# Norms of heads in a delta-rule decoder layer: head selector stationary in column tiles, reciprocals spread by a 0/1 matrix

## The diff under test

The squares become the moving operand. The stationary one is the head selector, padded with zeros to 32 columns so that keys take columns 0 to 15 and queries 16 to 31, and the four token tiles of 128 write partitions 0 to 31, 32 to 63, 64 to 95 and 96 to 127 of one bank, with keys and queries accumulated. The reciprocals then have heads on partitions, and one matmul for each half of 128 columns with a 0/1 matrix as stationary operand spreads them to features. ScalarE's expanded copies are dropped. VectorE builds the two constant matrices at the start of the stage.

```diff
--- before.py
+++ after.py
@@ -444,20 +444,20 @@
 
 
 
-    (squared, summed, rooted, beta_rooted, guarded, inverted, spread, turned, rb_ready, k_scaled, v_scaled, q_scaled) = (
+    (k_squared, q_squared, summed, rooted, beta_rooted, guarded, inverted, spread, rb_ready, k_scaled, v_scaled, q_scaled, drawn) = (
         sem("sc_" + n) for n in (
-            "squared", "summed", "rooted", "beta_rooted", "guarded", "inverted", "spread", "turned", "rb_ready",
-            "k_scaled", "v_scaled", "q_scaled"))
-    w["spent"] = [squared, summed, rooted, beta_rooted, guarded, inverted, spread, turned, rb_ready, k_scaled, q_scaled]
+            "k_squared", "q_squared", "summed", "rooted", "beta_rooted", "guarded", "inverted", "spread", "rb_ready",
+            "k_scaled", "v_scaled", "q_scaled", "drawn"))
+    w["spent"] = [k_squared, q_squared, summed, rooted, beta_rooted, guarded, inverted, spread, rb_ready, k_scaled, q_scaled]
     CW = CH * B
-    NN = 2 * TILES * H
     with ExitStack() as ctx:
         def mem(name, shape):
             return [ctx.enter_context(nc.sbuf_tensor(f"sc_{name}{i}", shape, F32)) for i in range(2)]
 
         sq = mem("sq", [P, 2, CW])
-        norm = mem("norm", [P, NN])
-        rexp = mem("rexp", [P, NN, HD])
+        norm = mem("norm", [P, P])
+        head_of = ctx.enter_context(nc.sbuf_tensor("sc_head_of", [P, 2, 2 * H], F32))
+        lanes_of = ctx.enter_context(nc.sbuf_tensor("sc_lanes_of", [P, TILES, 2, H, HD], F32))
         rb = mem("rb", [P, CW])
         ps_n = [ctx.enter_context(nc.psum_tensor(f"sc_ps_n{i}", [P, 512], F32)) for i in range(2)]
         ps_r = [ctx.enter_context(nc.psum_tensor(f"sc_ps_r{i}", [P, 2, CW], F32)) for i in range(2)]
@@ -489,49 +489,47 @@
             def squares(x, j):
                 if not isinstance(x, int) or x >= 2:
                     act.wait_ge(summed, x - 1)
-                nc.scalar.activation(sq[j][:, 0, :], chunk(kT, x), ACT.Square)
-                nc.scalar.activation(sq[j][:, 1, :], chunk(qT, x), ACT.Square).then_inc(squared, 1)
+                nc.scalar.activation(sq[j][:, 0, :], chunk(kT, x), ACT.Square).then_inc(k_squared, 1)
+                nc.scalar.activation(sq[j][:, 1, :], chunk(qT, x), ACT.Square).then_inc(q_squared, 1)
                 nc.scalar.activation(chunk(bT, x), chunk(bT, x), ACT.Sqrt).then_inc(beta_rooted, 1)
 
             def group(c, j):
                 act.wait_ge(summed, c + 1)
-                nc.scalar.activation(norm[j][:], ps_n[j][:, 0:NN], ACT.Sqrt).then_inc(rooted, 1)
+                if not isinstance(c, int) or c >= 2:
+                    act.wait_ge(spread, c - 1)
+                nc.scalar.activation(norm[j][:], ps_n[j][:, 0:P], ACT.Sqrt).then_inc(rooted, 1)
                 if not final(c):
                     squares(c + 1, 1 - j)
-                act.wait_ge(inverted, c + 1)
-                if not isinstance(c, int) or c >= 2:
-                    act.wait_ge(turned, c - 1)
-                nc.scalar.activation(rexp[j][:], norm[j][:].unsqueeze(2).to_broadcast([P, NN, HD]), ACT.Identity
-                                     ).then_inc(spread, 1)
             squares(0, 0)
             all_groups(act, group)
 
         @block.tensor
         def _(pe):
             def add_squares(x, j):
-                pe.wait_ge(squared, x + 1)
+                pe.wait_ge(k_squared, x + 1)
+                pe.wait_ge(q_squared, x + 1)
                 if not isinstance(x, int) or x >= 2:
                     pe.wait_ge(rooted, x - 1)
                 for i in range(2):
                     for n in range(TILES):
-                        o = (i * TILES + n) * H
-                        last = nc.tensor.matmul(ps_n[j][:, o:o + H], sq[j][:, i, n * P:(n + 1) * P], w["headsel"][:],
-                                                start=True, stop=True)
+                        last = nc.tensor.matmul(ps_n[j][32 * n:32 * n + 32, 0:P], head_of[:, i, :],
+                                                sq[j][:, i, n * P:(n + 1) * P], start=(i == 0), stop=(i == 1))
                 last.then_inc(summed, 1)
 
             def group(c, j):
                 if not final(c):
                     add_squares(c + 1, 1 - j)
-                pe.wait_ge(spread, c + 1)
+                pe.wait_ge(inverted, c + 1)
                 if not isinstance(c, int) or c >= 2:
                     pe.wait_ge(rb_ready, c - 1)
                     pe.wait_ge(q_scaled, c - 1)
                 for i in range(2):
                     for n in range(TILES):
-                        o = (i * TILES + n) * H
-                        last = nc.tensor.transpose(ps_r[j][:, i, n * P:(n + 1) * P],
-                                                   rexp[j][:, o:o + H, :].rearrange("p h d -> p (h d)"), w["ident"][:])
-                last.then_inc(turned, 1)
+                        last = nc.tensor.matmul(ps_r[j][:, i, n * P:(n + 1) * P],
+                                                lanes_of[:, n, i, :, :].rearrange("p h d -> p (h d)"), norm[j][:],
+                                                start=True, stop=True)
+                last.then_inc(spread, 1)
+            pe.wait_ge(drawn, 4)
             add_squares(0, 0)
             all_groups(pe, group)
 
@@ -558,7 +556,7 @@
 
             def scale(c, j):
                 dve.wait_ge(beta_rooted, c + 1)
-                dve.wait_ge(turned, c + 1)
+                dve.wait_ge(spread, c + 1)
                 dve.wait_ge(v_scaled, free2(c))
                 nc.vector.tensor_tensor(rb[j][:], ps_r[j][:, 0, :], chunk(bT, c), ALU.mult).then_inc(rb_ready, 1)
                 dve.wait_ge(rb_ready, c + 1)
@@ -569,6 +567,12 @@
                 invert(c, j)
                 if not first(c):
                     scale(c - 1, 1 - j)
+            nc.vector.tensor_copy(lanes_of[:].rearrange("p n i h d -> p (n i h) d"),
+                                  w["ident"][:].unsqueeze(2).to_broadcast([P, P, HD])).then_inc(drawn, 1)
+            nc.vector.memset(head_of[:], 0.0).then_inc(drawn, 1)
+            dve.wait_ge(drawn, 2)
+            for i in range(2):
+                nc.vector.tensor_copy(head_of[:, i, i * H:(i + 1) * H], w["headsel"][:]).then_inc(drawn, 1)
             all_groups(dve, group)
             scale(NCH - 1, 1)
 
```

## The program it belongs to

```python
k = k.reshape(Bx, Lx, H, HD)          # H = 16 heads, HD = 8
q = q.reshape(Bx, Lx, H, HD)
v = jax.nn.silu(v.reshape(Bx, Lx, H, HD))
knorm = jnp.linalg.norm(k, axis=-1, keepdims=True)
qnorm = jnp.linalg.norm(q, axis=-1, keepdims=True)
k = k / (knorm + EPS)
v = v / (knorm + EPS)
q = q / (qnorm + EPS)
o = _delta_rule(q, k, v, beta)
```

## Baseline

| What | Value |
|---|---|
| time, median of 3 | 1186.04 us (1183.43 to 1187.36) |
| profiled execution | 1181.0 us, its span 1179.3 us |
| busy share: TensorE, VectorE, ScalarE, GpSimd | 68%, 70%, 41%, 48% |
| first square of the scaling stage starts | 104.95 us |
| last issue of SyncE in the stage starts | 174.08 us |
| DMA over the whole span | 108.00 MB, 92 GB/s |

### Profiler output for the unedited kernel

How to read it: one execution, slowest core, us unless ns; L and a number is a source line. 1 busy time by engine, 2 the same in 40 slices (tenths; PEclk the granted TensorE clock), 3 DMA queues, 4 the chain that set the end, 5 groups by cost and what they waited for, 6 DMA issues and landing times. The chain is left out here.

```text
span 1179.3 us, 19220 instructions
## 1 busy us (share of the span) xinstructions
PE 806.0 (68%) x5756; PEld 626.4 (53%) x5756; DVE 825.6 (70%) x2123; ACT 485.7 (41%) x932; POOL 564.2 (48%) x674
## 2 busy tenths in 40 slices
PE   3763904667676757999988288878888507999900
PEld 2323901333334645777766067666667406999900
DVE  1893819999993665888886468898887505656557
ACT  1873504544443333444443155444443104666500
POOL 1000325666563456777876431344444652666621
PEclk9885555887887558999999589898888557999955
DMA  4535992776730125543330500000000012232142
GB/s 112 192 144 72 331 354 100 209 186 152 194 93 22 43 46 116 90 98 86 71 71 1 154 1 2 1 20 20 20 20 20 26 48 55 67 83 73 52 139 75
DMA packets 83669, 108.00 MB, mean 92 GB/s; under 512 B 18497, under 2 KB 51060, under 8 KB 81409
## 3 DMA queue, kind: packets, MB, share of 16 engines
q1 hardware_dynamic: 65024, 77.73, 25.3%
q0 software_dynamic: 6992, 26.92, 5.9%
q10 hardware_dynamic: 11568, 2.31, 1.6%
HBM read 73.60 MB, written 34.24 MB: 91 GB/s over the span
## 5 line engine op out<-in xcount | busy, mean ns | idle before, releaser
L1239 POOL TENSOR_TENSOR xa_hid_lo<-xa_hid,xa_hid_hi 128x512 fp32r<-128x512 f32 x96 | 134.6, 1417 | 51.1 <-ACT xa_hid_hi L1169 50.9
L1169 ACT ACTIVATE xa_hid_hi<-xa_hid 128x512 fp32r<-128x512 f32 x128 | 79.9, 632 | 116.5 <-DVE xa_hid L1206 115.8
L710 POOL TENSOR_TENSOR qs<-state,qrep 128x512 f32<-128x512 f32 x64 | 80.5, 1268 | 66.0 <-PE ps_o L764 40.2
L1206 DVE SCALAR_TENSOR_TENSOR xa_hid<-xa_ps_h,xa_gates 128x512 f32<-128x512 f32 x128 | 85.3, 685 | 35.9 <-PE xa_ps_h L1114 28.2
L775 PE MATMUL ps_g<-wsel,esel 128*16 128x512 f32 x64 | 43.2, 764 | 93.6 <-POOL wsel L718 93.4
L2015 POOL DMA_INDIRECT mixed_scr<-mo_y,mo_where x78 | 76.8, 985 | 42.2 <-POOL mo_where L2012 30.3
L764 PE MATMUL ps_o<-qs,ident 128*128 128x256 f32 x256 | 86.0, 495 | 0.0
L764 PEld LDWEIGHTS ps_o<-qs,ident 128*128 128x128 f32 x256 | 60.4, 248 | 45.7 <-issue 33.9
L668 ACT ACTIVATE state<-ps_state 128x256 f32<-128x256 f32 x128 | 42.2, 381 | 92.1 <-DVE ps_work L734 90.5
L2093 ACT ACTIVATE mo_gel<-mo_ps_h,mo_b 128x256 f32<-128x256 f32 x156 | 61.7, 475 | 39.4 <-PE mo_ps_h L2047 39.3
L2056 PE MATMUL mo_ps_y<-bT,mo_gel 128*128 x624 | 75.9, 275 | 0.0
(11 more groups left out here) (282 smaller groups left out, 2384.6 us busy)
## 6 DMA issues: line engine op xcount, KB each, us to landing
slots_scr<-empty_rows POOLq DMA_DIRECT2D x17, 1056.0 KB, 5.8
krep<-k_scr SPq DMA_DIRECT2D x64, 256.0 KB, 4.8
qrep<-q_scr SPq DMA_DIRECT2D x64, 256.0 KB, 7.5
xa_gates<-gate_scr SPq DMA_DIRECT2D x8, 2048.0 KB, 14.8
mo_rows<-slots_scr SPq DMA_DIRECT2D x39, 132.0 KB, 2.2
mo_mixed<-mixed_scr SPq DMA_DIRECT2D x8, 512.0 KB, 3.9
xs<-in_x_dram SPq DMA_DIRECT2D x8, 256.0 KB, 3.1
k_scr<-kT SPq DMA_DIRECT2D x8, 256.0 KB, 9.2
```

The lines of the kernel that those rows point to most:

```text
L710: nc.gpsimd.tensor_tensor(qs[hc % 2][:, :, t % HC, :], kept[t % 2][:], qrep[c % 2][:, :, t % CH, :], ALU.mult).then_inc(qs_made, 1)
L1169: nc.scalar.activation(hid_hi[m % NS][:], hid[m % NB][:], ACT.Identity).then_inc(high, 1)
L1206: nc.vector.scalar_tensor_tensor(out=hid[m % NB][:], in0=ps_h[m % NB][:], scalar=0.0, in1=gates[j][:, m // XC, :], op0=ALU.max, op1=ALU.mu ...
L1239: nc.gpsimd.tensor_tensor(hid_lo[m % NS][:], hid[m % NB][:], hid_hi[m % NS][:].bitcast(F32), ALU.subtract).then_inc(low_pool, 1)
```

## A guess before measuring

The prediction took full DMA engines to bound the stage's end; some 3 us gained in two rounds ahead of the first load would move it by 2 us in the likeliest case, giving 1184 us, range 1180 to 1189.

## On the chip

Change in run time: -0.53%.

| | before | changed |
|---|---|---|
| time, median beside each other | 1186.04 us | 1178.0 us |
| ratio | | 0.9947, 95% interval 0.9926 to 0.9967 |
| profiled execution, its span | 1181.0 us, 1179.3 us | 1179.54 us, 1177.8 us |
| the same comparison on a second occasion | 1183.53 us | 1179.39 us, ratio 0.9966, 0.9943 to 0.9988 |

The kernel became faster by 8.0 us on the first occasion and by 4.1 us on the second. The single profiled executions differ by 1.5 us only: that of the kernel before, at 1181.0 us, is shorter than each of the five timed on the first occasion (1183.43 to 1187.36). So what the change did is read in its stage.

What follows compares the result with a forecast made beforehand.

Steps and rivals of the forecast that it cites:

- What bounds the stage: Scaling stage, about 70 of 1179 us: its end is set by full DMA engines (1.04 in 134 to 144), not TensorE.
- TensorE's sums: Sums of squares in a round: 16 records with small weights take 0.9 us in place of 3.5 if column tiles overlap.
- the strongest rival: Column tiles run one after another: round 7.0 us, first load 3.4 us later, 1189.5 us; slower by over 0.3% given 0.11.
- The first sums come 2.6 us sooner less one, and the two rounds ahead of the first load gain some 3 us: Start of the scaling stage: ScalarE's table load and root give back about one of 2.6 us; two rounds gain some 3.
- The end of the stage moves by at most that, 2 us in the likeliest case: End of the scaling stage: DMA bytes stay, so it moves by at most the some 3 us gained ahead, likeliest 2.
- The rounds matter only through the moment at which the first replicated load may start: Rounds of the scaling stage: most of what they gain after the first replicated load may start is off the path.
- The spread: Spreading matmuls in a round: 16 records with full weights in place of 8, about 3.5 us in place of 1.95.

## Review

### Why the prediction was wrong

The prediction was 1184 us with a range of 1180 to 1189, most likely no measurable change; measured were 1178.0 against 1186.04 us, and 1179.39 against 1183.53 us on a second occasion. The main cause of the gain is that the scaling stage ends when its full DMA engines have done some 55 us of work, and the change starts that work sooner and fills the engines faster: from its first square the next stage began after 66.09 us in place of 70.42, 4.33 us sooner (65.21 in a second trace). Moments in the stage are counted below from its first square; the first write is its first DMA of empty rows, and the first load the first of SyncE's replicated loads.

- **What bounds the stage: right.** It was read from SyncE's unbroken issuing and the DMA share of 1.04. With the 9.73 MB of empty rows that GpSimd writes in the stage moved out of it, the stretch from the first replicated load to the next stage fell from 48.88 to 30.06 us.
- **TensorE's sums: right in kind and nearly in size.** Forecast were 0.9 us with overlapping column tiles; the trace shows 1.08 at the clock of 0.50 and 0.64 at 1.00. That the tiles would run one after another, with rounds of 7.0 us, was the strongest rival, and didn't come. The page "TensorE: Matmul & The Clock Gate" of the Trainium skill, Part 3 on row and column tiling, says that matmuls at different tiles of the array run concurrently, with a measured 2.38 times for three column tiles; the runs fit that, with 3.0 times for four (1.95 us without tiles, 0.64 with them, at the high clock). As the weight loads fell with the tiles too, from 1.87 to 0.38 us, they don't show the overlap by itself.
- **The first sums come 2.6 us sooner less one, and the two rounds ahead of the first load gain some 3 us: right.** The first sums took 1.08 us in place of 3.60, and their root came 3.00 us after the first square in place of 4.84. The first load started at 17.21 us in place of 20.46, 3.25 us sooner (16.44 in the second trace). With the sums done without column tiles the first write came at 14.48 us, no sooner than the 13.78 of the kernel before; so without the tiles the dropped copies bring no head start.
- **"The end of the stage moves by at most that, 2 us in the likeliest case": wrong.** This is the term that was mis-sized: it measured 4.33 us. The prediction took 3 us as a ceiling and a third off it without a reason. But what the full engines were given sooner they ended sooner: 3.25 us came ahead of the first load, and none of it was lost behind it, where another 1.08 came. With the first write put back to 13.66 us by a doubled first spread, and all later rounds as short as in the change, the next stage began at 69.30 us and the time was 0.9996 of the kernel before (0.9984 to 1.0009).
- **"The rounds matter only through the moment at which the first replicated load may start": wrong.** With that load put back to 20.58 us, by issuing the loads one round later, and the rest as in the change, the next stage still began at 65.42 us and the time was 0.9971 of the kernel before; stores and empty rows fed the engines meanwhile (0.88 busy). What counts is how soon the engines are full, over all queues. With the old pace of the rounds behind an unchanged first round the stretch from the first write to the first load was 7.11 us at 0.67 busy in place of 5.77 at 0.81, and the next stage began at 69.14 us. So a head start of 2.3 us came to 1.28 us at the stage's end with rounds of about the old pace (0.43 us slower up to the first load), and the short rounds without a head start to 1.12, while both together gave 4.33.
- **TensorE's clock was taken as it was.** The spread was priced at 3.5 us, at the pace of the old rounds; it takes 2.05 in most rounds, since the clock rose to 1.00. A round is 4.17 us, VectorE's length, where 4.4 was forecast. In the first trace this is a small part of the miss, as the first spread, the one that counts most, still ran at 3.79; in the second the clock rose inside it (3.02 us), and the first write came at 10.68 us in place of 11.44. The price of the strongest rival, 1189.5 us with rounds of 7.0, rested on the low clock too: without column tiles, with 16 records of full weights in both products, the rounds still took 4.17 us, since the clock rose, and the time was 1181.0 us, 0.9974 of the kernel before.
- **The range.** It was centred on 2 us below one median of the kernel before. That median moved by 2.5 us between occasions (1186.04 and 1183.53), as much as the forecast effect. On the second occasion the changed kernel's 1179.39 is still just outside.

What stays open: 3.7 of the 8.0 us of the first occasion are not found in the stage (8.0 less 4.33). The moment at which the stage starts doesn't explain them, as it lay at 103.75 us in one trace of the changed kernel and at 105.42 in the other (104.95 before). The traces past the stage show less gain and not more: the first matmul of the cross-attention came 5.8 us sooner (431.3 in place of 437.1 us of the span), the last copy of its result 1.9 us sooner (644.1 in place of 646.0), so 3.9 us were lost in a stage whose code is the same, at a mean granted clock of 0.95 in place of 0.97. It took 208.9 us in the one trace before, 212.8 and 213.3 in the two of the changed kernel, and 209.3 to 214.6 in the others; whether its earlier start does that, or it is scatter, isn't shown. So it is in part luck that the 4.1 us of the second occasion equal the 4.33 of the stage.

The medians don't rank the kernels as the stage does, either: with the next stage at 69.30 us the time was 0.9996 of the kernel before, with it at 69.14 and 69.75 (old pace of the rounds, no column tiles) 0.9971 and 0.9974, where the stage alone would give 0.9989 and 0.9994, just inside the intervals that reach 0.9992 and 0.9995. The account above rests on the marks in the stage, one trace for each kernel but the changed one, whose two traces differ by 0.88 us. The stretch from the first load to the next stage, full in every kernel, took 48.8 to 49.9 us with short rounds and 50.0 and 50.6 with long ones; whether the pace does that, or it is scatter, wasn't separated. The gain of the dropped copies alone wasn't tried.

### What to carry to other kernels

Where a stage ends on full DMA engines, look for the moment at which they become full, over all queues, not for the engine that is busiest. Latency taken off ahead of the first transfer came back whole here where the following rounds fed the engines without long gaps (2.2 us of it moved the end by 3.2), and by about half where they didn't (2.3 us moved it by 1.28). A faster steady round counts only while it still fills gaps. A queue that issues without a pause may only be waiting for room, and bytes of another queue that nobody waits for yet are then worth moving: with the nine writes of empty rows issued in the next stage instead, the stage ended about 19 us sooner (47.26 in place of 66.09), and a single execution took 1162.73 us. Where an effect of 4 us is forecast on a time that moves by 2.5 us between occasions, compare the marks inside the stage and centre the range with that scatter in it.

### What the runs showed of the hardware that was not expected

In the kernel before, TensorE was busy without a break from 111.15 to 146.80 us, with passes of 16 columns behind full weight loads and transposes between them, and its granted clock stayed at 0.50 (1.2 GHz). In the changed kernel, with passes of 128 columns in both products, it was granted 1.00 (2.4 GHz) from about 113.5 us on, and had it still while TensorE was busy for 7.33, then 4.10 of 10 us. With full weights and no column tiles, also in passes of 128 columns, it rose too, at about 115 us. So an engine shown busy all the time isn't thereby at its full clock; which trait of the old passes went with the low clock wasn't tried.
